# Router statistics and scores moved into the preceding stage; the first expert tile picked by matmul; slots of 260 values

**Profile.** One profiled execution on the slowest core, in us unless ns is written; L12 is line 12 of the kernel. 1 busy time (PEld: TensorE's weight loads), 2 busy tenths in 40 slices (PEclk: granted clock), 3 DMA queues, 4 the chain that ended last, 5 costly groups with the idle time before them and its releaser, 6 DMA issues. The chain is left out here.

```text
span 736.2 us, 20646 instructions
## 1 busy us (share of the span) xinstructions
PE 614.3 (83%) x8510; PEld 457.7 (62%) x8510; DVE 387.2 (53%) x934; ACT 335.3 (46%) x914; POOL 134.3 (18%) x210
## 2 busy tenths in 40 slices
PE   4679989888999999997578889986898740879995
PEld 2456666664566666665466654756897540769895
DVE  6436688785345555432458946777558660102121
ACT  1335556553445444452358746733572530414341
POOL 2012111003000000000423432225501114112121
PEclk9879999999999999998689989996999965799999
DMA  5950000006500000000400000000000086961110
GB/s 158 327 199 2 4 2 2 2 16 188 101 1 2 1 1 2 1 2 0 141 2 2 4 1 0 3 2 3 4 1 1 0 306 214 381 220 46 44 51 25
DMA packets 33165, 45.28 MB, mean 62 GB/s; under 512 B 7998, under 2 KB 26175, under 8 KB 32960
## 3 DMA queue, kind: packets, MB, share of 16 engines
q1 hardware_dynamic: 28672, 33.23, 13.9%
q0 software_dynamic: 2256, 7.37, 3.1%
q10 hardware_dynamic: 2160, 3.60, 1.7%
HBM read 36.83 MB, written 7.89 MB: 61 GB/s over the span
## 5 line engine op out<-in xcount | busy, mean ns | idle before, releaser
L388 ACT ACTIVATE a_pr<-a_bank,a_nms 128x160 f32<-128x160 f32 x128 | 49.2, 392 | 41.2 <-DVE a_nms L724 38.1
L2308 ACT ACTIVATE f_hb<-f_bank,cols 128x128 f32<-128x128 f32 x96 | 35.0, 368 | 60.4 <-PE f_bank L2426 49.6
L2426 PE MATMUL f_bank<-f_xts,f_w 128*128 x384 | 50.8, 290 | 0.8 <-DVE f_xts L2378 0.8
L2426 PEld LDWEIGHTS f_bank<-f_xts,f_w 128*128 128x128 f32 x384 | 49.3, 205 | 1.8 <-issue 1.2
L2436 PE MATMUL f_bank<-f_w,f_hb 128*128 128x256 f32 x192 | 44.6, 386 | 0.0
L628 DVE TENSOR_REDUCE a_negmx<-a_bank 128x2 f32<-128x320 f32 x64 | 30.4, 475 | 22.9 <-PE a_bank L860 22.9
L2436 PEld LDWEIGHTS f_bank<-f_w,f_hb 128*128 128x128 f32 x192 | 36.6, 196 | 4.7
L2387 DVE TENSOR_TENSOR f_yb<-f_bank,rows 128x256 f32<-128x256 f32 x12 | 5.1, 424 | 59.4 <-PE f_bank L2436 53.6
L408 ACT ACTIVATE a_lnv<-ln_mv,a_eps 128x1 f32<-128x1 f32 (+1 forms) x26 | 7.7, 295 | 62.5 <-DVE ln_mv L550 62.4
L359 POOL TENSOR_TENSOR a_spr<-a_linv,a_hm 128x128 f32<-128x128 f32 x32 | 12.1, 401 | 123.9 <-DVE a_linv L677 111.1
L2010 PE MATMUL de_ps<-e_ht,e_wqkv 128*128 128x512 f32 x64 | 32.3, 658 | 1.4 <-DVE e_cv L1840 1.4
(11 more groups left out here) (387 smaller groups left out, 1486.8 us busy)
## 6 DMA issues: line engine op xcount, KB each, us to landing
f_w<-in_f_w SPq DMA_DIRECT2D x16, 1024.0 KB, 10.1
slots<-a_zero POOLq DMA_DIRECT2D x1, 4112.0 KB, 18.6
f_xs<-slots ACTq DMA_DIRECT2D x13, 257.0 KB, 2.8
a_ct<-in_ctxt SPq DMA_DIRECT2D x15, 160.0 KB, 4.6
rows<-in_rows SPq DMA_DIRECT2D x1, 2120.0 KB, 10.6
x<-in_x SPq DMA_DIRECT2D x2, 512.0 KB, 5.1
b_wq<-in_b_wq SPq DMA_DIRECT2D x1, 1024.0 KB, 6.2
b_wk<-in_b_wk SPq DMA_DIRECT2D x1, 1024.0 KB, 8.6
```

The source lines that it names most:

```text
L388: i = act.activation(pr[:, p, j, k, :], s_bank[j][:, k * KW:(k + 1) * KW], ACT.Exp, bias=nms[:, p, j, k:k + 1], accum_out=rsum[:, p, 2 * j ...
L2308: act.activation(hb[:, m, :], bank[m % 4][:, 0:P], ACT.Gelu, bias=c.col("f_b1", e * FC + m)).then_inc(z["act"], 1)
L2426: j = pe.matmul(bank[m % 4][:, 0:P], w1[:, e, kk, m * P:(m + 1) * P], xts[:, bass.ds(i % 2, 1), kk, :].rearrange("p b n -> p (b n)"), star ...
```

**Old kernel.**

- time, median of 3 runs: 737.06 us (736.39 to 744.37)
- profiled execution: 737.92 us, span 736.2 us
- TensorE busy: 614.3 us (83%)
- VectorE busy: 387.2 us (53%)
- ScalarE busy: 335.3 us (46%)
- GpSimd busy: 134.3 us (18%)
- mean granted TensorE clock: 0.917
- stage F, first VectorE instruction: at 588.90 us of the span
- last TensorE instruction of the 12 expert tiles: ends at 728.8 us

**Reference program.**

```python
# end of the delta rule block
x = x + enc
h2 = _layernorm(x, ln2_g, ln2_b)
x_out = gelu(h2 @ W2 + b2) + x

# experts: e = 8, d = 256, F = 1024; their input is _layernorm(x_out) without gain and bias
logits = x @ Wr + br
idx = argmax(logits, axis=-1)
gates = softmax(logits)[idx]
for ei in range(e):
    h = gelu(xf @ W1[ei] + b1[ei])
    y = h @ W2[ei] + b2[ei]
    out = out + y * (gf * (idxf == ei))[:, None]
x_final = x_out + out
```

**Patch.**

- Stage E, per tile after the sum x: moments of x, turning of the raw x on TensorE, copy by ScalarE, and the product with centred router weights `cw` (Wr minus its column mean, so that the mean of x drops out). After the last tile: reciprocal root of all variances by Ln and Exp, and one scaling of the scores. Gain and bias of the second layer norm go into `w2g` and `w2b`, so that the copy of turned rows is one plain instruction rather than two.
- Stage F starts at the router's bias. Eight subtractions, eight running sums and the prefix over experts become one subtraction and two scans. ScalarE makes the normalized rows `xn`.
- Slots hold 260 values (raw row, gate, row number, reciprocal root, minus mean times root). Each tile after the first is normalized by ScalarE after it is read back.
- The first tile is not read back for its product: VectorE compares slot numbers with 0..127, and 16 products of `xn` with these 0/1 matrices add up to its turned rows.
- Three row buffers instead of one; a read waits for the output rows two tiles back and for GpSimd's copy of row numbers. The turn of the next tile's rows stands in the middle of the second product (m == 4) and no longer in the first (m == 3). Weights of expert 3 and later wait for the first two reads instead of the scatter.
- The small tables come in during stage D, and the 8 x 256 biases b2 during stage F (1 MB less at the start of the kernel).

```diff
-WX = 2 * D + 2
+WX = D + 4
+X_GATE, X_ROW, X_RS, X_NMR = D, D + 1, D + 2, D + 3
...
@@ stage E, ScalarE
             def turned_out(i):
                 t = VT[i]
                 act.wait_ge(z["xtp"], i + 1)
-                for k in range(KC):
-                    a = act.activation(ht[:, k, t * P:(t + 1) * P], bank[t][:, D + k * P:D + (k + 1) * P], ACT.Identity,
-                                       scale=c.col("e_g2", k), bias=c.col("e_b2", k))
-                a.then_inc(z["xtd"], 1)
+                act.activation(ht[:, :, t * P:(t + 1) * P], bank[t][:, D:2 * D].rearrange("p (k n) -> p k n", k=KC), ACT.Copy
+                               ).then_inc(z["xtd"], 1)
+
+            def raw_out(i):
+                t = VT[i]
+                act.wait_ge(z["ftp"], i + 1)
+                act.activation(ht[:, :, t * P:(t + 1) * P], bank[t][:, D:2 * D].rearrange("p (k n) -> p k n", k=KC), ACT.Copy
+                               ).then_inc(z["fxt"], 1)
...
+            act.preload_act_table_set("natural_log_exp_and_others")
+            raw_out(NT - 2)
+            raw_out(NT - 1)
+            act.wait_ge(z["fve"], 1)
+            act.activation(w.sd[:, :], w.ve[:, :], ACT.Ln).then_inc(z["flv"], 1)
+            act.wait_ge(z["flv"], 1)
+            act.activation(xb[:, :, X_RS:X_RS + 1].rearrange("p t n -> p (t n)"), w.sd[:, :], ACT.Exp, scale=-0.5).then_inc(z["frs"], 1)
@@ stage E, VectorE
+            def moments(i):
+                t = VT[i]
+                dve.wait_ge(z["xout"], i + 1)
+                dve.bn_stats(w.st[:, t, :], xb[:, t, 0:D]).then_inc(z["fst"], 1)
+                dve.wait_ge(z["fst"], i + 1)
+                dve.bn_aggr(w.mv[:, t, :], w.st[:, t, :]).then_inc(z["fmv"], 1)
...
             for i in range(NT):
...
                 x_out(i)
                 if i + 2 < NT:
                     biased(i + 2)
+                moments(i)
...
@@ stage E, TensorE
-            for i in range(NT):
-                turn_x(i)
-                if i:
-                    dense(i - 1)
-            dense(NT - 1)
+            for i in range(NT + 4):
+                if i < NT:
+                    turn_x(i)
+                if 0 < i <= NT:
+                    dense(i - 1)
+                if i > 3:
+                    if i < NT:
+                        pe.wait_ge(z["gel"], i - 3)
+                    turn_raw(i - 4)
+                if i > 4:
+                    logits(i - 5)
+            logits(NT - 1)
@@ stage F, SyncE
                 if e == 3:
-                    sp.wait_ge(z["scattered"], 16 * NT)
+                    sp.wait_ge(z["xs0"], 16)
+                    sp.wait_ge(z["xs"], 16)
@@ stage F, ScalarE
+            act.dma_start(b2[:, :], c.d["f_b2"].partition_broadcast(P)).then_inc(z["b2"], 16)
+            normed(0, 2)
...
             act.wait_ge(z["scattered"], 16 * NT)
-            act.dma_start(xs[:, :], slots[0:P, :]).then_inc(z["xs"], 16)
+            act.dma_start(xs[:, 0, :], slots[0:P, :]).then_inc(z["xs0"], 16)
+            act.dma_start(xs[:, 1, :], slots[P:2 * P, :]).then_inc(z["xs"], 16)
+
+            def next_rows(i):
+                act.wait_ge(z["xs"], i * 16 + 16)
+                act.wait_ge(z["xst"], i + 1)
+                act.nop(nofuse=True)
+                a = of_tile(i + 1)
+                act.activation(xsn[:, :], a[:, 0:D], ACT.Identity, scale=a[:, X_RS:X_RS + 1], bias=a[:, X_NMR:X_NMR + 1]
+                               ).then_inc(z["nrm"], 1)
+                act.wait_ge(z["yb"], i + 1)
+                act.wait_ge(z["row"], i + 1)
+                act.nop(nofuse=True)
+                act.dma_start(of_tile(i + 2), slots[bass.ds(i * P + 2 * P, P), :]).then_inc(z["xs"], 16)
 
             def hidden(e, i):
-                act.wait_ge(z["xst"], i + 1)
-                act.wait_ge(z["kept"], i + 1)
-                act.nop(nofuse=True)
-                act.dma_start(xs[:, :], slots[bass.ds(i * P + P, P), :]).then_inc(z["xs"], 16)
                 for m in range(FC):
                     act.wait_ge(z["hid"], i * FC + (m + 1))
                     act.activation(hb[:, m, :], bank[m % 4][:, 0:P], ACT.Gelu, bias=c.col("f_b1", e * FC + m)
                                    ).then_inc(z["act"], 1)
+                    if m == 3:
+                        next_rows(i)
@@ stage F, VectorE
-            for t in range(NT):
-                dve.wait_ge(z["run"], t + 1)
-                dve.tensor_tensor(run[:, t + 1, :], run[:, t, :], bank[5][:, E * t:E * t + E], ALU.add).then_inc(z["run"], 1)
...
+            dve.tensor_tensor_scan(run[:, :], again, bank[7][:, 0:E * NT], 0.0, ALU.mult, ALU.add).then_inc(z["run"], 1)
...
+            for g in range(2):
+                half = slice(4 * g, 4 * g + 4)
+                dve.tensor_tensor(pick[:, half, :], place.unsqueeze(1).to_broadcast([P, 4, P]),
+                                  pos[:, half].unsqueeze(2).to_broadcast([P, 4, P]), ALU.is_equal).then_inc(z["pick"], 1)
@@ stage F, TensorE
+            for g in range(2):
+                pe.wait_ge(z["pick"], g + 1)
+                pe.wait_ge(z["xn"], 4 * g + 4)
+                for t in range(4 * g, 4 * g + 4):
+                    for k in range(KC):
+                        m = pe.matmul(bank[4 + 2 * k][:, 0:P], xn[:, t, k * P:(k + 1) * P], pick[:, t, :], start=(t == 0),
+                                      stop=(t == NT - 1))
+            m.then_inc(z["picked"], 1)
...
                     j.then_inc(z["hid"], 1)
-                    if m == 3:
-                        pe.wait_ge(z["xs"], i * 16 + 32)
-                        turn()
                 pe.wait_ge(z["yb"], i + 1)
                 for m in range(FC):
+                    if m == 4:
+                        pe.wait_ge(z["nrm"], i + 2)
+                        turn()
```

More of the change, by code:

```diff
@@ L1235, in _ @@
             sp.dma_start(c.e_mt[:, :, :], c.d["levels"]).then_inc(z["weights"], 16)
-            sp.wait_ge(z["weights"], 144)
+            sp.dma_start(c.f_small[0][:, :, :], c.d["f_wr"].rearrange("(k p) n -> p k n", p=P)).then_inc(z["weights"], 16)
+            for t, n in zip(c.f_small[1:], ("before", "ones", "f_tab", "f_ids")):
+                sp.dma_start(t[:, :], c.d[n]).then_inc(z["weights"], 16)
+            sp.wait_ge(z["weights"], 224)
         @block.gpsimd
@@ L1469, in decay_inputs, with constants @@
                               start=(kk == 0), stop=(kk == KC - 1))
+            def constants():
+                for k in range(KC):
+                    pe.matmul(bank[4][:, 0:D], c.col("e_b2", k).to_broadcast([P, P]), c.e_w2[:, k, :], start=(k == 0), stop=(k == KC - 1))
+                for k in range(KC):
+                    pe.matmul(bank[4][:, D:D + E], c.f_small[2][:, :], c.f_small[0][:, k, :], start=(k == 0), stop=(k == KC - 1))
             turn_x(0)
@@ L1488, in _ @@
                     if t == 4:
-                        pe.wait_ge(z["weights"], 144)
+                        pe.wait_ge(z["weights"], 224)
                     pe.wait_ge(z["ht"], t - 3)
@@ L1515, in _ @@
                     weigh(t - 1)
+                if t == NT + 1:
+                    constants()
 LEVELS = 6
@@ L1540, in stage_e @@
         i2, i2z, hm, mt = c.e_i2, c.e_i2z, c.e_half, c.e_mt
+        w2b = sb("w2b", [P, D])
+        w2g = sb("w2g", [P, KC, D])
+        cw = sb("cw", [P, KC, E])
+        wr, ids = c.f_small[0], c.f_small[4]
+        xb = c.xb
         irep = sb("irep", [P, NB, S])
@@ L1633, in _ @@
                                ).then_inc(z["g"], 1)
+            for k in range(KC):
+                pool.tensor_scalar(w2g[:, k, :], w2[:, k, :], c.col("e_g2", k), None, ALU.mult).then_inc(z["w2g"], 1)
+            pool.tensor_copy(xb[:, :, X_ROW:X_ROW + 1].bitcast(U32).rearrange("p t n -> p (t n)"), ids[:, :]).then_inc(z["ids"], 1)
             pool.wait_ge(z["rss"], 1)
@@ L1970, in _ @@
             gated(0)
-            for i in range(5, NT):
-                o_sums(i)
+            o_sums(5)
+            gated(1)
+            o_sums(6)
+            o_sums(7)
             o_means(1)
-            gated(1)
-            o_scales(1)
             gated(2)
             for i in range(NT):
+                if i == 1:
+                    o_scales(1)
                 if i + 3 < NT:
@@ L2052, in _ @@
             project(1)
+            pe.wait_ge(z["w2b"], 1)
+            pe.wait_ge(z["cw"], 1)
             for kk in range(KC):
@@ L2170, in dense, with turn_raw, logits @@
                 for kk in range(KC):
-                    a = pe.matmul(bank[t][:, 0:D], ht[:, kk, t * P:(t + 1) * P], w2[:, kk, :], start=(kk == 0), stop=(kk == KC - 1))
+                    a = pe.matmul(bank[t][:, 0:D], ht[:, kk, t * P:(t + 1) * P], w2g[:, kk, :], start=(kk == 0), stop=(kk == KC - 1))
                 a.then_inc(z["f2"], 1)
+            def turn_raw(i):
+                t = VT[i]
+                pe.wait_ge(z["xout"], i + 1)
+                for k in range(KC):
```

(84 more changed lines are left out.)

144 lines of the change are left out of this document (71 added, 73 removed).

**Predicted.** The kernel's end was taken as a serial chain from stage E's last sum to TensorE's end. Gains of 7.3, 3, 10.3 and 5.5 us, together 26, less 1 us for added constants, gave 712 us, range 704 to 724.

**After the run.** The kernel now needs 3.2% less time.

The changed kernel takes 713.41 us (median of 4 runs, 709.67 to 718.62) against 736.79 us before (also a median of 4 runs): a ratio of 0.968, 95% interval 0.964 to 0.973. Measured again on another occasion it is 713.62 us against 739.28, ratio 0.967 (0.964 to 0.970). The forecast was 712 us, range 704 to 724.

What follows compares the result with a forecast made beforehand.

Steps and rivals of the forecast that it cites:

- 1 us given back: Stage E: constants added there were expected to cost 1 us, taken off the 26 us total gain.
- Statistics, turns and scores inside stage E: Stage E: its loop becomes VectorE bound and ends 4.7 us later, but 12 us up to the logits go; net 7.3 us.
- Routing: Start of stage F, logits to slot numbers: scans and fused steps cut 7.7 us to about 4.6; net 3 us.
- From slot numbers to tile 1: Stage F: 31.9 us become about 21.5, as tile 0 runs during the scatter; net 10.3 us.
- Tiles 1 to 11: End of stage F: 8.5 of 88.2 us are stalls and half clock; three buffers leave 3 us; net 5.5 us.
- The way to be slower: Stage F: scatter and reads queue behind weights, ScalarE's wait costs 3 us a tile; 745 us; chance of slower 0.02.

**Why the prediction was right, and where a term was off.**

The time was forecast as 712 us, from four terms less 1 us given back; it came out at 713.4. The direction held, and so did the sum: 26.1 us were forecast for the four terms and 23.9 measured, as stretches between marks in the traces of the kernel before and the changed one. That the time lies within 1.4 us of the forecast is partly luck, since one term was 3.7 us too large and another 1.5 us too small. A third term was right as a stretch, but the place of the work, which it was forecast from, was not its cause.

**Main cause.** The kernel is faster mainly because tile 0's turned rows are picked by matmul and not read back, and because the rows of later tiles are read half a tile earlier. Of some 24 us between stage E's first sum and TensorE's end, two parts carry 14. With the pick alone undone, so that tile 0 is read back and turned like the others, tile 1 starts 32.7 us after the slot numbers instead of 25.3: 7.4 us (6.6 against a second trace of the changed kernel, with 26.1). With the reads alone put back to one tile ahead, tiles 1 to 11 take 88.0 us instead of 81.2: 6.8 us, all but 0.2 of what they had gained over the kernel before (88.2). The other 10 us are assigned by subtraction only, and their cause is not shown. They go with the shorter chain from logits to slot numbers, 7.7 us to 4.4, and with the new way to the router's scores, in which the raw rows are turned without waiting for their statistics. No run put either of these back, and how much of an earlier slot number is given back at the scatter, as below, is open for both.

**Statistics, turns and scores inside stage E, forecast 7.3 us: the stretch is right, the cause is not.** The distance between two sums in stage E was forecast at 1.25 us and measured at 1.23 to 1.30, stage E ended 5.0 us later after its first sum than before (forecast 4.7), and the stretch from the first sum to the router's bias shrank from 20.0 us to 13.0. But with this work put back at the start of stage F, the kernel took 713.2 us against 713.6 on the same chip, and tile 1 started 44.9 us after the first sum against 44.2 (42.6 against 42.7 in an earlier pair of traces). What the earlier slot numbers gain, the scatter waits for. With the work in stage E, stage F and its loads of weights start 13.0 us after the first sum instead of 8.0, and the scatter meets them: its last part lands in 6.0 to 6.2 us rather than 2.4 to 3.7. The prediction added its terms as if they were independent; it did count 2 us for this traffic, in the term from slot numbers to tile 1.

**Routing, forecast 3 us:** measured 3.3, as a stretch.

**From slot numbers to tile 1, forecast 10.3 us: the mis-sized term, measured 6.6.** That the pick carries this stretch was right, as the run without it shows. The prediction said that tile 0 runs while the scatter does, and that tile 1 then needs the scatter (15 us with traffic), one read, normalizing, a turn and half a product, 21.5 us in all; it took 25.3. Two steps were off. The scatter landed 16.3 us after the slot numbers, and the reads took 4.6 us more (issued at 610.87, ScalarE normalizes at 615.45). And tile 0 did not run on: ScalarE waits for the scatter before it issues the reads, and its GELUs of tile 0 stand behind, so TensorE idled 9.4 us. Removing one of the two gains little: with the reads issued by SyncE tile 1 started 25.7 and 26.0 us after the slot numbers, and with the weights of experts 1 and 2 held back until these reads had landed, 23.3. Both together gave 18.9. The Trainium skill, on its page "DMA: Bandwidth & Descriptors" (section "Issuing engines are not separate DMA queues"), says that DMAs started by different engines run on the same 16 DMA engines and interleave, and that starting them on several engines saves only the sequencer's time to initiate them. For the transfer the runs agree: from the second read's issue to ScalarE's use of its rows it took 4.6 and 4.4 us when ScalarE issued, 4.5 and 4.7 when SyncE did. For the kernel more than issue time was at stake once the weights were held back: then the same move brought tile 1 from 23.3 to 18.9 us, because the GELUs no longer stood behind ScalarE's wait.

**Tiles 1 to 11, forecast 5.5 us: measured 7.0.** The prediction kept 3 us of waits under the weights' traffic; 11 unhindered tiles of 7.25 us are 79.75, so only 1.5 of the 81.2 us were left. With rows read half a tile earlier, TensorE's timeline of tiles 1 to 11 marks no wait for rows, although the median read took 4.2 us to land and one 7.3 us until ScalarE used it (issued at 637.95, used at 645.28).

**The way to be slower** (scatter behind 7 MB, reads in the same traffic, ScalarE blocked 3 us in each tile) happened in its first part, at 3.2 us for the landing. Its second part did not: after tile 1's start the timeline marks one wait, 0.86 us.

**The 1 us given back** for constants added in stage E can't be read: up to stage E's first sum the changed kernel was 4.2 us earlier than the kernel before in the first pair of traces, and two traces of one and the same kernel differ there by up to 3.9 us.

**The clock.** In the run without the pick TensorE had no work for 22.8 us, the granted clock was 0.50 of full speed (1.2 of 2.4 GHz) in that time and 0.54 during tile 0, and 32 products took 6.65 us against 3.73 in a later tile. In the changed kernel, with the picks ahead of it, they took 5.4 (2.05 and 3.39 in two halves; 5.8 in its second trace), so some 0.8 to 1.2 us of the pick's 7.4 are clock. The Trainium skill, page "TensorE: Matmul & The Clock Gate" (section "Part 1: The HAM clock gate (the "warmup" mystery)"), puts it as "the default state is throttled, and activity releases the throttle"; this trace agrees, with 0.50 in the idle stretch and 1.00 from 627.2 us on.

**What to carry to other kernels.**

When a change makes several steps in a row earlier, ask at each handover to a DMA what else is in flight at the new time: an earlier scatter can meet a bulk load that the later one missed, and the gain is given back. To value such a part, undo it alone and measure up to a mark behind the next shared resource, not up to its own end. And when two waits overlap, removing one can show little or nothing (here 2.0 us and none, against 6.4 for both); try both together before calling one harmless.

**What was not expected of the hardware.**

- The last of eight scatters of 128 rows landed in 2.4 to 3.7 us when the bulk loads were mostly done or held back (92 to 184 GB/s moved meanwhile), and in 5.8 to 6.2 us when the DMA engines moved 391 to 400 GB/s, most of it weights.
- TensorE's clock was lower behind an idle stretch of 6.4 us in tile 0 (granted clock 0.64 in the 8.9 us behind it): with the first two reads of slots issued by SyncE, the turn behind it took 0.69 us instead of 0.38, eight products 3.78 instead of 1.89, and the next tile's first product 4.75 instead of 3.73. In a second trace of this kernel, behind 6.65 us, they took 0.69, 3.18 and 3.73. That ate what the earlier start of tile 0 could have given.
- Untouched stages shift by some us from trace to trace: the first sum of stage E's end stood at 574.87 to 582.92 us in kernels whose code ahead of it is nearly the same, as much as a third of the effect under study. Two traces of one kernel, with those reads issued by SyncE, differ by 3.9 us there (576.96 and 580.84); from 352 to 436 us the granted clock was 0.89 in one and 0.83 in the other.
